# Adding the residual to the attention heads with an identity matmul, and one head more of a shared product on VectorE

## The edit

TensorE adds one matmul a pair to the projection: the identity times the pair's two blocks of `X`, 256 columns in float32, accumulated into the same PSUM bank. ScalarE then copies the bank into `X`, in place of VectorE's addition, one copy a pair, after the gelus of the first tile of step b for pair b - 4. VectorE waits for these copies before the statistics of each quarter. `H_DVE` goes from 4 to 5, so GpSimd's second product of a pair has 11 heads (1408 columns) in place of 12 (1536), and VectorE's has 640 columns in place of 512.

```diff
--- before.py
+++ after.py
@@ -36,7 +36,7 @@
 NG = NT // 4
 OWN = 11
 
-H_DVE = 4
+H_DVE = 5
 T_FIRST = 10
 QKV_APART = T_FIRST + 2
 HEADS_APART = T_FIRST - 3
@@ -626,6 +626,11 @@
                 wait(act, s_ao, b)
                 act.copy(OT, heads_bank(b)[:, 0:256]).then_inc(s_otsb, 1)
 
+            def add_heads(b):
+                act.wait_ge(s_ao, b + 1)
+                act.copy(X[:, 2 * b:2 * b + 2, :].rearrange("p a d -> p (a d)"), heads_bank(b)[:, 0:256])\
+                    .then_inc(s_xup, 1)
+
             def pair_exp(b):
                 act.wait_ge(s_sub, b + 1)
                 wait(act, s_pv, b)
@@ -658,6 +663,8 @@
                 for c in range(max(len(tiles), 3)):
                     if c < len(tiles):
                         gelus(0, tiles[c])
+                    if c == 0 and 4 <= b < NPAIR + 4:
+                        add_heads(b - 4)
                     if b + 2 < NPAIR and c in qkv_at(b):
                         evac_qkv(b + 2, qkv_at(b).index(c))
                     if c == (1 if b < T_FIRST else 2) and b < NPAIR:
@@ -845,6 +852,8 @@
                 pe.wait_ge(s_otsb, b + 1)
                 pe.matmul(heads_bank(b)[:, 0:256].rearrange("p (t d) -> p t d", t=2), ones3[:, :],
                           b3[:, None, B_O0:B_O0 + D].to_broadcast([P, 2, D]), start=True, stop=False)
+                pe.matmul(heads_bank(b)[:, 0:256].rearrange("p (t d) -> p t d", t=2), ident, X[:, 2 * b:2 * b + 2, :],
+                          start=False, stop=False)
                 for t in range(2):
                     i = pe.matmul(heads_bank(b)[:, t * P:(t + 1) * P], OT[:, t * P:(t + 1) * P],
                                   w1s[:, W_O0:W_O0 + D], start=False, stop=(t == 1))
@@ -1191,11 +1200,6 @@
                 link(dve.tensor_reduce(Mx, raw, AX.X, ALU.max))
                 dve.tensor_tensor(S3, raw, Mx[:, :, None].to_broadcast([P, 2 * H, H]), ALU.subtract).then_inc(s_sub, 1)
 
-            def add_heads(b):
-                dve.wait_ge(s_ao, b + 1)
-                xv = X[:, 2 * b:2 * b + 2, :].rearrange("p a d -> p (a d)")
-                dve.tensor_tensor(xv, xv, heads_bank(b)[:, 0:256], ALU.add).then_inc(s_xup, 1)
-
             def weighted(b):
                 dve.wait_ge(s_exp, b + 1)
                 summed = mark(dve.tensor_reduce(Sm, psP[:, :].rearrange("p (n g) -> p n g", g=H), AX.X, ALU.add))
@@ -1211,8 +1215,6 @@
                 i.then_inc(s_pv, 1)
                 dve.wait_ge(s_v, summed)
                 inverted = mark(dve.reciprocal(Rc, Sm))
-                if b >= 3:
-                    add_heads(b - 3)
                 dve.wait_ge(s_pv, b + 1)
                 reduced = mark(dve.tensor_reduce(O, prodv.rearrange("p (n g) -> p n g", g=H), AX.X, ALU.add))
                 divided[b] = max(inverted, reduced)
@@ -1285,18 +1287,14 @@
                     scores(b)
                 if b >= 1:
                     weighted(b - 1)
-            for b in (NPAIR - 3, NPAIR - 2):
-                add_heads(b)
-
             for q in range(4):
+                dve.wait_ge(s_xup, 8 * q + 8)
                 for i in (2 * q, 2 * q + 1):
                     if i < ADD_POOL:
                         dve.wait_ge(s_comb, i + 1)
                     else:
                         combine(0, X, i)
                 stats_of(X, 16 * q, 16 * q + 16)
-                if q == 0:
-                    add_heads(NPAIR - 1)
                 variance(16 * q, 16 * q + 16, 2)
                 inverse_root(5 + q, 16 * q, 16 * q + 16, 2).then_inc(s_shift, 1)
                 dve.wait_ge(s_shift, q + 1)
```

## The computation

```python
q = apply_rope(q)          # (B, T, 16, 8)
k = apply_rope(k)
att = jnp.einsum('bthd,btgd->bthg', q, k) / jnp.sqrt(jnp.float32(Dh))
att = jax.nn.softmax(att, axis=-1)
out = jnp.einsum('bthg,btgd->bthd', att, v)
return out.reshape(B, T, D) @ Wout + bout
...
x = x + attn(xn) + ffn(xn)     # layer 0, then layer 1 with a convolution in place of the attention
```

## Baseline

| | us |
|---|---|
| median of 3 runs (lowest to highest) | 1212.68 (1210.67 to 1214.4) |
| profiled execution, device time | 1210.2 |
| its span in the profile | 1208.4 |
| TensorE busy | 1010.2 (84%) |
| VectorE busy | 749.3 (62%) |
| ScalarE busy | 573.9 (47%) |
| GpSimd busy | 768.4 (64%) |

### Profiler output for the unedited kernel

How to read it: one execution, slowest core, us unless ns; L and a number is a source line. 1 busy time by engine, 2 the same in 40 slices (tenths; PEclk the granted TensorE clock), 3 DMA queues, 4 the chain that set the end, 5 groups by cost and what they waited for, 6 DMA issues and landing times.

```text
span 1208.4 us, 19116 instructions
## 1 busy us (share of the span) xinstructions
PE 1010.2 (84%) x6498; PEld 853.7 (71%) x6498; DVE 749.3 (62%) x976; ACT 573.9 (47%) x1502; POOL 768.4 (64%) x691
## 2 busy tenths in 40 slices
PE   5646787799999999999724789999889999999994
PEld 4512333367888888888614679999878889989984
DVE  7877999999999999999999764111220300000018
ACT  1300111157787778787514763000056666666651
POOL 4147766658888888888878247777624644544530
PEclk9868877899999999999956889999989999999997
DMA  9923323325556656565281033999949767777749
GB/s 284 381 82 132 121 96 126 117 80 167 168 168 176 178 171 178 163 182 171 84 320 71 35 100 96 323 319 316 314 129 306 210 203 204 198 207 200 201 151 351
DMA packets 120246, 226.04 MB, mean 187 GB/s; under 512 B 16961, under 2 KB 80405, under 8 KB 118102
## 3 DMA queue, kind: packets, MB, share of 16 engines
q1 hardware_dynamic: 102164, 188.45, 50.5%
q0 software_dynamic: 17600, 35.71, 8.1%
q10 hardware_dynamic: 386, 0.66, 0.2%
HBM read 157.33 MB, written 67.42 MB: 186 GB/s over the span
## 4 chain that ended last, share of the span: by engine, by line
PE 42%; POOL 22%; DVE 16%; DMA 10%; issue 7%; ACT 2%; SPq 0%; POOLq 0%; DVEq 0%; ACTq 0%
POOL BG L319 12%; PE ps L830 9%; PE ps L817 9%; POOL y_tok L525 9%; PE ps L859 9%; DMA FF<-sorted_x 4%; DVE BG L1166 3%; PE ps L961 2%; DMA TPB<-in_kpad 2%; DMA FF<-in_kpad 2%; PE ps L925 2%; PE ps L963 2%; PE ps L804 2%; POOL sorted_x L517 2%; PE ps L772 2%
## 5 line engine op out<-in xcount | busy, mean ns | idle before, releaser
L525 POOL DMA_INDIRECT y_tok<-FF,yidx x284 | 281.0, 990 | 193.5 <-ACT FF L605 130.8
L517 POOL DMA_INDIRECT sorted_x<-XN,idx x256 | 246.9, 964 | 95.0 <-issue 81.0
L830 PEld LDWEIGHTS ps<-FF 128*128 128x128 f32 x2272 | 266.4, 193 | 19.6 <-issue 9.0
L830 PE MATMUL ps<-FF 128*128 128x128 f32 x2272 | 278.5, 276 | 0.0
L817 PE MATMUL ps<-FF 128*128 128x256 f32 x1136 | 271.2, 382 | 0.0
L595 ACT ACTIVATE FF<-ps,FF 128x256 f32<-128x256 f32 x568 | 231.5, 474 | 25.9 <-PE ps L817 25.4
L817 PEld LDWEIGHTS ps<-FF 128*128 128x128 f32 x1136 | 205.8, 192 | 23.2 <-ACT FF L595 0.8
L319 POOL TENSOR_TENSOR BG<-TPB 128x2048 f32<-128x2048 f32 (+1 forms) x42 | 166.5, 3994 | 13.9 <-DVE BG L1192 13.5
L1360 DVE TENSOR_TENSOR BG<-BG,ps 128x512 f32<-128x512 f32 x16 | 10.5, 685 | 224.0 <-PE ps L995 223.8
L859 PE MATMUL ps<-BG,cst 128*128 128x512 f32 x176 | 106.0, 771 | 50.5 <-DVE BG L1166 50.5
L1206 DVE TENSOR_TENSOR BG<-ps,TPB 128x1024 f32<-128x1024 f32 x128 | 147.5, 1215 | 0.0
(11 more groups left out here) (208 smaller groups left out, 1429.4 us busy)
## 6 DMA issues: line engine op xcount, KB each, us to landing
FF<-in_moe SPq DMA_DIRECT2D x142, 514.0 KB
TPB<-in_kpad SPq DMA_DIRECT2D x22, 1024.0 KB, 7.7
sorted_x<-TPB SPq DMA_DIRECT2D x36, 520.0 KB, 4.4
FF<-sorted_x SPq DMA_DIRECT2D x142, 130.0 KB, 2.1
BG<-y_tok SPq DMA_DIRECT2D x12, 1024.0 KB, 9.9
FF<-in_kpad SPq DMA_DIRECT2D x10, 1024.0 KB, 7.7
y_tok<-FF,yidx POOLq DMA_INDIRECT x284
xt_d<-BG SPq DMA_DIRECT2D x16, 256.0 KB, 4.0
```

Source lines behind the costliest of these rows:

```text
L517: pool.indirect_dma_start(sorted_x[layer], bass.IndirectOffsetOnAxis(ap=idx[:, k, j:j + 1], axis=0), XN[:, j, :], None).then_inc(s_sc[part ...
L525: pool.indirect_dma_start(y_d[layer], bass.IndirectOffsetOnAxis(ap=yidx[:, G % 4, r:r + 1], axis=0), ys[:, G % 4, r * D:(r + 1) * D], None ...
L830: t = pe.matmul(psY[:, r * P:(r + 1) * P], hT[:, G % 2, m, r * P:(r + 1) * P], wc[:, G % 4, HID + m * D:HID + (m + 1) * D], start=False, s ...
```

## Forecast, written ahead of the run

The prediction took GpSimd and VectorE together to bound the steps with experts, VectorE alone those before. Gains of 4 us, 2 us and 1.5 us at the end sum to 7.5 us less, 1205 us, range 1200 to 1211.

## Measured

New time over old: 0.9975, so close to no change.

The changed kernel takes 1208.9 us (median of 20 runs, 1206.4 to 1211.48), the kernel before beside it 1211.87 us: a ratio of 0.9975, 95% interval 0.9966 to 0.9983. That is 3.0 us less (2.1 to 4.1); 7.5 us were forecast.

The account below looks back on a forecast made before the run.

Parts of the forecast that it names:

- steps before the experts: Before about 310 us: seven or eight steps, set by VectorE alone, lose 0.28 us each, 2 us.
- steps with experts: From about 310 to 600 us: GpSimd's and VectorE's steps shorten; after waits 0.2 us a step, 4 us over 20 steps.
- end of the attention stage: VectorE no longer waits 2.56 us before the statistics; half of about 3 us counted, 1.5 us less.
- the discount: Steps with experts: TensorE, at 16.30 us with hardly any slack, eats some gain by its waits, leaving 0.2 us a step.
- Before that, VectorE alone sets the step: Before about 310 us: VectorE is the only limit, so its lost addition shortens seven or eight steps by 0.28 us each.
- The rival: TensorE already sets the step: 0.26 us and a 0.4 us stall lengthen 20 steps, 13 us, about 1222 us; slower 0.07.

## Review

### Why the forecast was wrong: the direction held, the size did not

The forecast was 7.5 us less: 2 us in the steps before the experts, 4 us in the steps with experts, 1.5 us at the end of the attention stage. Measured were 3.0 us (ratio 0.9975, 0.9966 to 0.9983), and 4.6 us in a second measurement (0.9962, 0.9946 to 0.9979).

**The main cause.** The change gains almost only in one place, the 21 steps that run beside the experts: 352.6 us before, 348.3 after, 4.2 us. There VectorE and GpSimd set the step together, and only shortening both shortens it. With the addition taken from VectorE but GpSimd's product left long, VectorE waited for GpSimd and the kernel was 0.3% slower than before; with the product shortened but the addition left on VectorE, every step took 16.82 to 16.89 us and the time did not change (ratio 0.9985, 0.9968 to 1.0003).

**Steps with experts: right.** I said that VectorE would come to 16.50 us and GpSimd to 16.51, and that waits would leave 0.2 us of gain a step. The step went from 16.70 and 16.88 us alternately to 16.50 and 16.75, 0.2 us a step. The size was right in part by luck, for my reason for the discount, TensorE's lack of slack, was not the true one. I counted 0.26 us for TensorE's identity pass; it is two instructions and 0.43 us, as the row I took for eight matmuls held four. Yet it cost nothing: with the pass left out, 16 steps took 265.0 us against 265.2 with it. A second pass cost 0.25 us a step. VectorE's own work, 16.50 us, is the limit in the steps of three tiles of experts; in those of four VectorE waits 0.25 us for GpSimd's product, while GpSimd waits for almost nothing.

**Steps before the experts: the step that failed.** "Before that, VectorE alone sets the step" was wrong, and it carried 2 us of the sum; the prediction had no row of that stage for it. Both kernels take 17.06 us a step there, and the six steps from pair 3 to pair 9 take 98.3 us before and 98.5 after. VectorE waited for ScalarE's copies of the next keys 5.5 us in eight steps before and 7.3 us after; the 0.28 us taken off VectorE only lengthened this wait. The period is a ring: VectorE's products, TensorE's sums of them (10.1 us, their first part at 1.2 GHz, a granted clock of 0.50), the projection of the pair after next queued behind the sums, and ScalarE's copies of it. VectorE's busy share of 96% there hid it; the rest was one wait, before the same instruction in every step. With that projection moved ahead of the sums and its copies ahead of the exponential, the step became VectorE's, and there the missing addition was worth 1.8 us over six steps (93.8 and 92.0 us): of the time before, the kernel before then took 0.9907 and the changed one 0.9858.

**End of the attention stage: too large.** I counted 1.5 us because the statistics of layer 1 no longer wait for the last additions. They did start 7.5 us earlier, but the first row of layer 1 that ScalarE normalises waits for GpSimd's additions of the experts' outputs: they hold up VectorE's small operations, 2.2 us in place of 0.19. From VectorE's last reciprocal of the attention to that row it was 22.7 to 25.0 us in four traces with the attention's additions on VectorE (24.0 on average), 23.7 to 23.9 in three of the change: 0.2 us. With two of GpSimd's additions taken away it fell to 20.3.

**After it.** The forecast let the lead run to the end as it was. At that first normalised row it is 5.5 us in the two traces, 645.2 and 639.7 us; about 1 us of this is the spread of the kernel before, whose 25.0 us are the longest of the four. From that row to the end the kernel before took 563.2 us and the changed one 566.5 and 567.9 in two traces. Ten traces of kernels with the same work there lie between 563.2 and 569.0, the kernel before at the low end, so how much of this loss is the change's is not shown. Two parts of it stand in the traces. TensorE's projections of layer 1 lost 1.2 us to the clock (6.1 us at 1.2 GHz in place of 3.5), and 0.4 us of this shows as a wait of GpSimd. GpSimd's 128 scatters of rows for the experts took 168.4 us in place of 167.0, this wait included; 0.8 us more is one gap between two scatters, 5.3 us in place of 4.5, for which the profile names no engine. The experts of layer 1, with the same work, took 289.5 to 295.6 us from kernel to kernel. With 0.2 us for the end of the attention stage the lead is some 4.5 us; the medians, 3.0 and 4.6 us less, leave at most about 1.5 us of it open.

**The rival.** I gave a slower kernel 7%, by TensorE as the limit and a stall behind ScalarE's copy. The pass without the shorter product did make the kernel 0.3% slower, but by GpSimd's scatters, 2.5 us longer over 16 steps, and the whole change did not: TensorE had room for one pass.

### What to carry to other kernels

When two engines set a step together, shorten both in one change; each half alone may measure as nothing or as a loss. An engine that is busy 96% need not be the limit: if its few idle moments fall before the same instruction in every step and end with the same releaser, follow that releaser round the ring before counting a saving. And count matmuls by instructions in the row, as a float32 matmul here is two.

### What the runs showed of the hardware beyond that

- More work made a stage faster. With one useless 256-column pass more for each of six pairs, TensorE's sums took 7.1 to 8.8 us in place of 10.1 (granted clock 1.00 in place of 0.66 from 200 to 210 us), and six steps took 92.0 us in place of 98.5.
- VectorE operations of 0.19 us took 2.2 us beside GpSimd's additions of 2.3 to 2.4 us, so that the time of a small chain there went by GpSimd's instructions, not by its own.
- Taking 8 to 10 us off TensorE's stretch of projections left the time of both kernels where it was: GpSimd's 128 scatters, 167 us, then ended last, and TensorE stood idle for 14.29 us before the experts of layer 1.
